# Order of the first loads, and layer 1's norm by transposing centred tokens, in a four-layer conditioned transformer

## The chip, the cores and the metric

The kernel runs on the 8 cores of one Trainium2 chip. Each core computes one of the 8 sequences of the batch, with no exchange between cores, and all load the same weights. The metric is the device time of one execution on the slowest core, in microseconds. The engines are TensorE (PE; PEld is its weight load), VectorE (DVE), ScalarE (ACT), GpSimd (POOL) and SyncE (SP).

## The reference

Input are tokens `x` (8, 128, 128), a conditioning vector of 128 per sequence, and a mask. Four layers of width 128 with 16 heads run one after the other. Layers 0, 2 and 3 are softmax attention and an MLP, each behind a norm that is scaled and shifted by the conditioning. Layer 1 is a linear attention:

```
# layer 0 (begin)
cond = jax.nn.silu(c) @ wc.T + bc          # six vectors: shift, scale, gate; shift, scale, gate
h = _ln(x) * (1.0 + sc1) + sh1
x = x + g1 * _gqa_attn(h, wq, wk, wv, wo)
...
# layer 1
xn = layer_norm(x, norm_g, norm_b)         # (x - mean) * rsqrt(var + 1e-5) * norm_g + norm_b
q = (xn @ Wq + bq).reshape(B, T, H, dh)
k = (xn @ Wk + bk).reshape(B, T, H, dh)
v = (xn @ Wv + bv).reshape(B, T, H, dh)
q = jax.nn.softmax(q, axis=-1)
k = jax.nn.softmax(k, axis=1)
ctx = jnp.einsum('bnhd,bnhl->bhdl', k, v)
y = jnp.einsum('bnhd,bhdl->bnhl', q, ctx).reshape(B, T, D)
scale, shift = jnp.split(jax.nn.silu(emb) @ emb_W + emb_b, 2, axis=-1)
h = layer_norm(y, sn_g, sn_b) * (1.0 + scale) + shift
x = x + gate_msa * (jax.nn.silu(h) @ out_W + out_b)
```

## The kernel before

Everything is float32 and stays in SBUF from the loads on. Tokens are a 128x128 tile with tokens on partitions. The five engines' programs are written out by hand, each in its own block, and tied by counting semaphores: the order of the code is the order of each queue. There is no scheduler.

**The head.** SP issues the eleven weight loads of `LOADS` (L304) and, behind the first, the tokens (L311). The first load is `shift0a` and `scale0a`, the second `q0`, `k0`, `v0`, the third the gates' weights; the fourth waits for the second's landing. ScalarE's queue issues the small vectors (`vec`, L393), the first 136 columns of the constants (L394: the identity for transposes and the head masks) and the gates' bias row (L396), and only then loads its SiLU table (L399 is the line of every table load). It makes `sil` = SiLU(c) over 128 columns (L464), loads the table with Exp and Ln, copies the identity to `ident_r` (L467) and spreads the four key heads' weights to sixteen, `k_spread` (L469). GpSimd fills constants (`ones`, `v_pad`, `head_ones`) and takes the root of norm 0a (`rstd`, L329, a power of -0.5). VectorE fills `gate_rows` and `rows` with zeros (L629, L630), then takes the statistics of the tokens (`bn`, L537) and makes `xhat` (L562). TensorE runs fillers (`keep_warm`, products of 128x512 with constants that nothing reads): six, then two that stand behind the wait for `sil`. Behind these come the conditioning product (`sil` with `w`, two float32 products of two passes each), the transpose of `xhat` (L711), the product of the gates' bias row (`gate_rows`, `ones`), and the first product of attention, `hT` with `k_spread`.

**A norm** comes in two forms. The plain form goes `bn` (statistics), `mv`, `base` = variance + 1e-5 (VectorE), `rstd` (GpSimd), `xhat` = (x - mean) * rstd, transpose on TensorE, and `hT` = turned * a + b on VectorE out of PSUM (L591). Layer 1's norm 1a is of this form, with a = `g1` and b = `b1`. Layer 2's and layer 3's attention norms are of another: `xhat` is only centred, or not even that, its transpose is copied by ScalarE (`xcT`, L454), TensorE spreads `rstd` over a bank by a product with the identity (`spread_roots`), and `hT` is the elementwise product of the two (L577). The scale is folded into the weights there, and the shift is a product of its own that runs earlier.

**Layer 1** begins behind the last product of layer 0's MLP: three products with the bias rows (`per_feature`, `per_column`), the conditioning product cond2a, two fillers, the transpose of 1a, the conditioning product cond1, then four products with `hT` (k, q, v, and q once more turned). VectorE takes the maxima, ScalarE `exp_kT`, TensorE transposes that (L924), and so on. `cnd` (L605) holds the results of the conditioning products and lets GpSimd make `mod_a` and `mod_b`; the product of `exp_k` overwrites their bank and waits for it.

## Time and profile before

| | us |
|---|---|
| median of 3 runs | 66.14 (65.91 to 66.52) |
| profiled execution | 65.29 |
| its span on the slowest core, core 7 | 63.5 |
| span of the fastest core, core 0 | 62.9 |
| busy: PE, PEld, ACT, DVE, POOL | 56.4, 41.4, 36.5, 27.4, 12.4 |

The span is from a core's first instruction to its last. The profiled execution is one run of its own, and what lies around the span in it is 1.79 us. TensorE's granted clock is 1.000 on all eight cores in this table's sense: nothing took it down. The clock's two levels of 1.2 and 2.4 GHz at the start of a program are read from the durations of like products. TensorE is busy for 89% of the span, with fillers and with float32 products of small tiles that mostly wait in a chain with the other engines, so the busy shares don't tell what binds; the chain of waits and the timeline do.

### The profile page before, as it was taken

The numbers are of one execution on the slowest core, as the hardware profiler recorded it, in microseconds if no ns is written. First come the engines' busy times: TensorE is split into PE (matmuls) and PEld (weight loads), VectorE is DVE, ScalarE is ACT, GpSimd is POOL, SyncE is SP. The second block draws the span as 40 slices with busy tenths as digits, with TensorE's granted clock in tenths as the row PEclk, the third lists the DMA queues.
The fourth block names the chain that finished last, engine by engine and source line by source line (L and its number), as shares of the span: only waits on it lengthen the run. The fifth ranks groups of instructions, "written<-read, shape, count | busy, mean of one in ns | idle before, by whom it ended". The sixth has DMA issues, their size and how long they took to land.

```text
span 63.5 us, 1337 instructions; the slowest of 8 cores (62.9 to 63.5 us)
## 1 busy us (share of the span) xinstructions
PE 56.4 (89%) x519; PEld 41.4 (65%) x519; DVE 27.4 (43%) x80; ACT 36.5 (57%) x85; POOL 12.4 (20%) x41
## 2 busy tenths in 40 slices
PE   5979999999999889969979999999989999968950
PEld 1228656988599467926754898889764596717940
DVE  2734688104623363553368931530028930123620
ACT  0596271969974638409434396967588096940810
POOL 6109107600050308030780000000300000030000
PEclk9999999999999999999999999999999999999999
DMA  0844487999980000000000000000000000000001
GB/s 0 191 66 151 55 287 218 259 334 259 329 314 30 0 0 0 5 0 5 10 0 0 0 0 0 10 0 0 0 0 0 0 0 0 10 0 0 0 0 41
DMA packets 2376, 4.09 MB, mean 64 GB/s; under 512 B 449, under 2 KB 1218, under 8 KB 2370
## 3 DMA queue, kind: packets, MB, share of 16 engines
q1 hardware_dynamic: 2016, 3.91, 21.1%
q10 hardware_dynamic: 290, 0.09, 0.6%
q8 instruction: 4, 0.07, 0.4%
q0 software_dynamic: 64, 0.01, 0.3%
q14 instruction: 2, 0.02, 0.1%
HBM read 3.94 MB, written 0.07 MB: 63 GB/s over the span
## 4 chain that ended last, share of the span: by engine, by line
PE 55%; issue 19%; ACT 9%; DVE 7%; POOL 3%; ACTq 2%; POOLq 1%; DVEq 0%
PE psum L689 52%; PE psum L711 3%; POOL rstd L329 3%; ACT L399 2%; ACT q_head L414 2%; DVE hT L591 1%; DVE xhat L562 1%; DVE bn L537 1%; POOLq L95 1%; ACTq L396 1%; ACT q_round L411 1%; ACT hs L494 1%; ACT exp_kT L483 1%; ACTq L394 1%; ACTq L393 1%
## 5 line engine op out<-in xcount | busy, mean ns | idle before, releaser
L399 ACT ACT_TABLE_LOAD x11 | 14.1, 1283 | 2.5 <-issue 2.3
L689 PE MATMUL psum<-const-bfloat16-1.0 128*128 128x512 bf16 x38 | 12.8, 431 | 1.2 <-PEq L1044 0.8
L329 POOL TENSOR_TENSOR rstd<-base,minus_half 128x1 f32<-128x1 f32 x6 | 3.4, 558 | 31.7 <-DVE base L530 22.4
L620 DVE TENSOR_REDUCE neg_max<-psum 128x4 fp32r<-128x512 f32 x12 | 7.5, 683 | 0.7 <-PE psum L689 0.7
L689 PEld LDWEIGHTS psum<-ident_r,neg_max 128*128 128x128 f32 x48 | 5.6, 190 | 2.1 <-DVE neg_max L620 1.5
L689 PEld LDWEIGHTS psum<-const-bfloat16-1.0 128*128 128x128 bf16 x38 | 3.9, 107 | 4.0 <-issue 1.8
L407 ACT ACTIVATE probsT<-psum 128x512 f32<-128x512 f32 x8 | 4.1, 603 | 3.6 <-PE psum L689 3.6
L689 PE MATMUL psum<-ident_r,neg_max 128*128 128x128 f32 x48 | 6.0, 277 | 0.0
L689 PE MATMUL psum<-hT,w 128*128 128x128 f32 x30 | 4.5, 285 | 0.2
L627 DVE TENSOR_TENSOR att<-psum,inv_sums 128x128 f32<-128x128 f32 x3 | 0.9, 291 | 8.2 <-PE psum L689 8.2
L689 PEld LDWEIGHTS psum<-hT,w 128*128 128x128 f32 x30 | 3.7, 191 | 0.9 <-DVE hT L591 0.9
L689 PE MATMUL psum<-q_head,k_full 32*128 32x512 f32 x24 | 3.9, 640 | 0.4
L689 PE MATMUL psum<-probsT,head_ones 128*32 128x128 f32 x96 | 4.0, 278 | 0.2 <-ACT probsT L407 0.2
L711 PE MATMUL psum<-const,xhat 128*128 128x128 f32 x7 | 2.3, 329 | 1.6 <-DVE xhat L562 0.9
L689 PE MATMUL psum<-probsT,v_pad 128*32 128x128 f32 x96 | 3.7, 273 | 0.0
L711 PEld LDWEIGHTS psum<-const,xhat 128*128 128x128 f32 x7 | 1.0, 146 | 4.0 <-DVE xhat L562 2.3
L407 ACT ACTIVATE probsT<-psum,mask_bias 128x512 f32<-128x512 f32 x4 | 2.4, 688 | 1.8 <-PE psum L689 1.8
L444 ACT ACTIVATE x<-psum 128x128 f32<-128x128 f32 x7 | 1.9, 274 | 2.2 <-PE psum L689 1.0
L689 PE MATMUL psum<-hT,w_mod 128*128 128x128 f32 x16 | 2.5, 291 | 0.7 <-DVE hT L577 0.7
L689 PE MATMUL psum<-x,const 128*128 128x128 f32 x14 | 3.1, 303 | 0.0
L537 DVE BATCH_NORM_STATS2 bn<-psum 128x6 f32<-128x128 f32 x4 | 1.2, 298 | 4.4 <-PE psum L689 4.4
L689 PEld LDWEIGHTS psum<-sil,w 128*128 128x128 f32 x16 | 2.7, 231 | 0.4 <-issue 0.3
(148 smaller groups left out, 102.1 us busy)
## 6 DMA issues: line engine op xcount, KB each, us to landing
w<-weights SPq DMA_DIRECT2D x3, 512.0 KB, 8.8
w<-weights SPq DMA_DIRECT2D x3, 256.0 KB, 4.4
w<-weights SPq DMA_DIRECT2D x2, 384.0 KB, 7.8
w<-weights SPq DMA_DIRECT2D x1, 320.0 KB, 4.2
w<-weights SPq DMA_DIRECT2D x1, 128.0 KB, 2.5
w<-weights SPq DMA_DIRECT2D x1, 96.0 KB, 4.0
const<-constants SPq DMA_DIRECT2D x1, 72.0 KB, 6.1
const<-constants ACTq DMA_DIRECT2D x1, 68.0 KB, 3.5
```

The source lines that it names most:

```text
L95: with ExitStack() as ctx:
L329: nc.gpsimd.tensor_tensor(rstd[:, :], base[:, :], minus_half[:, :], ALU.pow).then_inc(rstd_ready, 1)
L393: act.dma_start(vec[:, :], vec_in).then_inc(vec_loaded, 16)
L399: nc.scalar.preload_act_table_set(functions)
L407: nc.scalar.activation(probsT[:, r, :, :].rearrange("p i t -> p (i t)"), bank(4 + r, BANK), ACT.Exp, bias=masked)\
L414: nc.scalar.activation(q_head[:, i, :], bank(Q_BANK), ACT.Copy, scale=of_head(i, "of_head_scaled")).then_inc(q_head_ready[0], 1)
L444: nc.scalar.activation(x[:, :], bank(STREAM), ACT.Copy).then_inc(x_ready, 1)
L537: nc.vector.bn_stats(bn[:, :], stats_src).then_inc(stats_read, 1)
L620: nc.vector.tensor_reduce(neg_max[:, r, :], bank(r, BANK).rearrange("p (i k) -> p i k", i=NI), AX.X, ALU.max, negate=True)\
L627: nc.vector.tensor_tensor(att[:, :], bank(VALUE_BANK), inv_sums[:, :], ALU.mult).then_inc(att_ready, 1)
L689: return nc.tensor.matmul(out, lhsT, rhs, start=start, stop=stop)
L711: nc.tensor.transpose(bank(turn_bank(which)), xhat[:, :], ident).then_inc(turned, 1)
```

## The change

It moves the first DMAs and takes two fillers out, and it gives norm 1a the second form:

- SP issues the tokens first and then the loads.
- The constants' first columns are issued by GpSimd's queue, as its first instruction, not by ScalarE's.
- ScalarE loads its SiLU table behind the vectors' issue; the gate row's DMA stands behind the table load.
- The two fillers behind the wait for `sil` and the two ahead of transpose 1a are gone.
- Norm 1a: `xhat` is centred tokens, read from PSUM. ScalarE copies the transpose with the scale `g1` (a column) into `xcT`. TensorE spreads `rstd`. VectorE multiplies. The shift `b1` goes into four products of its own, broadcast over the columns, with k, q (two ways) and v.
- cond2a stands behind the spreading product, cond1 behind the four products with `hT`. The table with Exp is loaded ahead of the two copies on ScalarE, and the copy of x comes last.

```diff
--- before.py
+++ after.py
@@ -64,11 +64,12 @@
 GATED = (5, 6, 7, 0)
 FOLDED = [("2a", 3 * D), ("2m", F), ("3a", 3 * D)]
 ATTENTIONS = (0, 2, 3)
+SPREAD = ("1a", "2a", "2m", "3a")
 SUMS = [("out", 0), ("down", 0), ("out", 1), ("out", 2), ("down", 2), ("out", 3), ("down", 3)]
 
 
 
-IDLE = {("norm", 0, "a"): 0, ("norm", 0, "m"): 4, ("norm", 1, "a"): 2, ("norm", 1, "s"): 3, ("norm", 2, "a"): 0,
+IDLE = {("norm", 0, "a"): 0, ("norm", 0, "m"): 4, ("norm", 1, "s"): 3, ("norm", 2, "a"): 0,
         ("norm", 2, "m"): 2, ("norm", 3, "a"): 0, ("norm", 3, "m"): 5, ("modulate", 0, "a"): 0,
         ("modulate", 0, "m"): 1, ("modulate", 1, "s"): 2, ("modulate", 2, "a"): 2, ("modulate", 2, "m"): 1,
         ("modulate", 3, "m"): 0, "scores": 2, "sums": 2,
@@ -262,8 +263,11 @@
         def turn_bank(which):
             return 0 if which in ("0a", "2a", "3a") else 7
 
+        def spread_no(which):
+            return SPREAD.index(which) + 1
+
         def spread_bank(which):
-            return {"2a": 1, "2m": 6, "3a": 4}[which]
+            return {"1a": 2, "2a": 1, "2m": 6, "3a": 4}[which]
 
         def wait_weights(eng, name):
             eng.wait_ge(w_loaded[next(i for i, load in enumerate(LOADS) if name in dict(load))], 16)
@@ -305,10 +309,9 @@
 
         @block.sync
         def _(sp):
+            sp.dma_start(x[:, :], x_in).then_inc(x_loaded, 16)
             for i in range(len(LOADS)):
                 load(sp, i)
-                if i == 0:
-                    sp.dma_start(x[:, :], x_in).then_inc(x_loaded, 16)
                 if i == 2:
                     sp.wait_ge(w_loaded[1], 16)
                 if i == 5:
@@ -319,6 +322,7 @@
 
         @block.gpsimd
         def _(pool):
+            pool.dma_start(const[:, 0:EARLY], const_in[:, 0:EARLY]).then_inc(const_loaded, 16)
             nc.gpsimd.memset(minus_half[:, :], -0.5).then_inc(half_made, 1)
             nc.gpsimd.memset(ones[:, :], 1.0).then_inc(ones_made, 1)
             nc.gpsimd.memset(v_pad[:, :, :, :], 0.0).then_inc(v_zeroed, 1)
@@ -391,9 +395,6 @@
         @block.scalar
         def _(act):
             act.dma_start(vec[:, :], vec_in).then_inc(vec_loaded, 16)
-            act.dma_start(const[:, 0:EARLY], const_in[:, 0:EARLY]).then_inc(const_loaded, 16)
-            act.wait_ge(gate_rows_zeroed, 1)
-            act.dma_start(gate_rows[0:1, :], gate_rows_in).then_inc(gate_rows_loaded, 16)
             def table(functions):
 
                 nc.scalar.preload_act_table_set(functions)
@@ -437,7 +438,7 @@
                 elif norm[0] == "3":
                     act.wait_ge(sum_done, sum_no(kind, layer))
                     nc.scalar.activation(square[:, :], bank(STREAM), ACT.Square, accum_out=sum_sq[:, :]).then_inc(sum_sq_ready, 1)
-                elif norm == "2a":
+                elif norm in ("1a", "2a"):
                     act.wait_ge(xhat_ready, norm_no(norm))
                 else:
                     act.wait_ge(stats_read, norm_no(norm))
@@ -451,7 +452,8 @@
             def copy_turned(which):
 
                 act.wait_ge(turned, norm_no(which))
-                nc.scalar.activation(xcT[:, :], bank(turn_bank(which)), ACT.Copy).then_inc(xcT_ready, 1)
+                gain = vcol("g1") if which == "1a" else 1.0
+                nc.scalar.activation(xcT[:, :], bank(turn_bank(which)), ACT.Copy, scale=gain).then_inc(xcT_ready, 1)
 
             def gelu(layer):
                 m = (0, 2).index(layer)
@@ -460,6 +462,8 @@
                     nc.scalar.activation(hid[:, c, :], bank(c), ACT.Gelu, bias=vcol(f"bup{layer}", c)).then_inc(hid_ready, 1)
 
             table("silu_and_others")
+            act.wait_ge(gate_rows_zeroed, 1)
+            act.dma_start(gate_rows[0:1, :], gate_rows_in).then_inc(gate_rows_loaded, 16)
             act.wait_ge(vec_loaded, 16)
             nc.scalar.activation(sil[:, :], vcol("c").broadcast_to([128, D]), ACT.Silu).then_inc(sil_ready, 1)
             table("natural_log_exp_and_others")
@@ -475,8 +479,9 @@
             act.wait_ge(c_done, 1)
             nc.scalar.activation(c_b[:, :], bank(6), ACT.Copy).then_inc(c_copied, 1)
             gelu(0)
+            table("natural_log_exp_and_others")
+            copy_turned("1a")
             copy_x("down", 0, "1a")
-            table("natural_log_exp_and_others")
 
 
             act.wait_ge(max_k_ready, 1)
@@ -544,7 +549,7 @@
                         dve.wait_ge(std_ready, ACT_ROOTS.index(which) + 1)
                         nc.vector.reciprocal(rstd[:, :], std[:, :]).then_inc(inv_std_ready, 1)
                         return
-                    if which == "2a":
+                    if which in ("1a", "2a"):
                         link(nc.vector.bn_aggr(mv[:, :], bn[:, :]))
                         nc.vector.tensor_scalar(base[:, :], mv[:, 1:2], EPS, None, ALU.add).then_inc(var_ready, 1)
                         nc.vector.tensor_scalar(xhat[:, :], stats_src, mv[:, 0:1], None, ALU.subtract).then_inc(xhat_ready, 1)
@@ -567,13 +572,13 @@
                 normalise(which, bank(STREAM), x[:, :], sum_no(kind, layer))
 
             def modulate(which):
-                if which in MCOL:
+                if which in SPREAD:
                     if which == "2m":
                         dve.wait_ge(turned, norm_no(which))
                         link(nc.vector.tensor_copy(xcT[:, :], bank(turn_bank(which))))
                     else:
-                        dve.wait_ge(xcT_ready, ("2a", "3a").index(which) + 1)
-                    dve.wait_ge(spread, list(MCOL).index(which) + 1)
+                        dve.wait_ge(xcT_ready, ("1a", "2a", "3a").index(which) + 1)
+                    dve.wait_ge(spread, spread_no(which))
                     nc.vector.tensor_tensor(hT[:, :], bank(spread_bank(which)), xcT[:, :], ALU.mult).then_inc(hT_ready, 1)
                     return
                 n = NORMS.index(which)
@@ -583,10 +588,7 @@
                     dve.wait_ge(cond_done, 2)
                     nc.vector.tensor_tensor(mod_b[:, n:n + 1], bank(COND_BANK, 1, 0), vcol("bshift0m"), ALU.add)
                     link(nc.vector.tensor_scalar(mod_a[:, n:n + 1], bank(COND_BANK, 1, T), vcol("bscale0m"), 1.0, ALU.add, ALU.add))
-                if which == "1a":
-                    a, b = vcol("g1"), vcol("b1")
-                else:
-                    a, b = mod_a[:, n:n + 1], mod_b[:, n:n + 1]
+                a, b = mod_a[:, n:n + 1], mod_b[:, n:n + 1]
                 dve.wait_ge(turned, norm_no(which))
                 nc.vector.tensor_scalar(hT[:, :], bank(turn_bank(which)), a, b, ALU.mult, ALU.add).then_inc(hT_ready, 1)
 
@@ -897,7 +899,6 @@
 
             keep_warm(IDLE["start"], 7)
             pe.wait_ge(sil_ready, 1)
-            keep_warm(2, 7)
             wait_weights(pe, "shift0a")
             mm(bank(COND_BANK, T, 0), wcol("shift0a"), sil[:, :])
             mm(bank(COND_BANK, T, T), wcol("scale0a"), sil[:, :]).then_inc(cond_done, 1)
@@ -911,15 +912,21 @@
             per_feature(0, row("bk1"))
             per_column(1, row("bq1"))
             per_column(5, row("bv1"))
+            wait_weights(pe, "q1")
+            shift_b = vcol("b1").broadcast_to([D, T])
+            mm(bank(0), wcol("k1"), shift_b, start=False, stop=False)
+            mm(bank(1), shift_b, wcol("q1"), start=False, stop=False)
+            turn("1a", 0)
+            mm(bank(5), shift_b, wcol("v1"), start=False, stop=False)
+            mm(bank(3), wcol("q1"), shift_b, stop=False)
+            spread_roots("1a")
             condition(6, 2, "cond2a")
-            turn("1a", IDLE["norm", 1, "a"])
-            condition(6, 0, "cond1", last=True)
             pe.wait_ge(hT_ready, hT_no("1a"))
-            wait_weights(pe, "q1")
             mm(bank(0), wcol("k1"), hT[:, :], start=False).then_inc(lin_done, 1)
             mm(bank(1), hT[:, :], wcol("q1"), start=False).then_inc(lin_done, 1)
             mm(bank(5), hT[:, :], wcol("v1"), start=False).then_inc(lin_done, 1)
-            mm(bank(3), wcol("q1"), hT[:, :], stop=False)
+            mm(bank(3), wcol("q1"), hT[:, :], start=False, stop=False)
+            condition(6, 0, "cond1", last=True)
             pe.wait_ge(exp_kT_ready, 1)
             nc.tensor.transpose(bank(2), exp_kT[:, :], ident).then_inc(lin_done, 1)
             pe.wait_ge(max_q_ready, 1)
```

TensorE at the start, before: fillers, the conditioning product (`sil`, `w`), the transpose (`const`, `xhat`), the gates' bias product, and the first products of attention.

```order
L689 MATMUL psum<-const-bfloat16-1.0 128x512 x6
L689 MATMUL psum<-const-bfloat16-1.0 128x512 [waits sil_ready]
L689 MATMUL psum<-const-bfloat16-1.0 128x512
L689 MATMUL psum<-sil,w 128x128 [waits w_loaded0]
L689 MATMUL psum<-sil,w 128x128
L711 MATMUL psum<-const,xhat 128x128 [waits xhat_ready,const_loaded]
L689 MATMUL psum<-gate_rows,ones 128x256 [waits gate_rows_loaded,ones_made]
L689 MATMUL psum<-hT,k_spread 128x128 [waits k0_ready,w_loaded1,hT_ready]
L689 MATMUL psum<-hT,w 128x128
```

The same place after:

```order
L691 MATMUL psum<-const-bfloat16-1.0 128x512 x6
L691 MATMUL psum<-sil,w 128x128 [waits w_loaded0,sil_ready]
L691 MATMUL psum<-sil,w 128x128
L713 MATMUL psum<-const,xhat 128x128 [waits xhat_ready,const_loaded]
L691 MATMUL psum<-gate_rows,ones 128x256 [waits gate_rows_loaded,ones_made]
L691 MATMUL psum<-hT,k_spread 128x128 [waits k0_ready,w_loaded1,hT_ready]
L691 MATMUL psum<-hT,w 128x128
```

The two fillers that waited for `sil_ready` are gone, and the conditioning product takes that wait over.

ScalarE at the start, before, from its first instruction to the spreading of the key weights:

```order
L393 DMA vec<-vectors 128x39
L394 DMA const<-constants 128x136
L396 DMA gate_rows<-gate_bias_rows 1x256 [waits gate_rows_zeroed]
L399 ACT_TABLE_LOAD
L464 ACTIVATE sil<-vec 128x128 [waits vec_loaded]
L399 ACT_TABLE_LOAD
L467 ACTIVATE ident_r<-const 128x128 [waits const_loaded]
L469 ACTIVATE k_spread<-w 128x128 [waits w_loaded1]
```

And after:

```order
L397 DMA vec<-vectors 128x39
L400 ACT_TABLE_LOAD
L466 DMA gate_rows<-gate_bias_rows 1x256 [waits gate_rows_zeroed]
L468 ACTIVATE sil<-vec 128x128 [waits vec_loaded]
L400 ACT_TABLE_LOAD
L471 ACTIVATE ident_r<-const 128x128 [waits const_loaded]
L473 ACTIVATE k_spread<-w 128x128 [waits w_loaded1]
```

Of three DMAs ahead of the first table load one is left there, one is behind it, and the constants' is on GpSimd's queue.

TensorE from the bias products of layer 1 to the transpose of `exp_kT`, before (`vec`, `w` is cond2a; `sil`, `w` is cond1):

```order
L689 MATMUL psum<-ones,rows 128x128 [waits rows_loaded,ones_made]
L689 MATMUL psum<-rows,ones 128x128 x2
L689 MATMUL psum<-vec,w 128x128 [waits w_loaded6]
L689 MATMUL psum<-vec,w 128x128
L689 MATMUL psum<-const-bfloat16-1.0 128x512 x2
L711 MATMUL psum<-const,xhat 128x128 [waits xhat_ready]
L689 MATMUL psum<-sil,w 128x128 [waits w_loaded5]
L689 MATMUL psum<-sil,w 128x128
L689 MATMUL psum<-hT,w 128x128 [waits w_loaded5,hT_ready]
L689 MATMUL psum<-w,hT 128x128 x2
L689 MATMUL psum<-hT,w 128x128
L924 MATMUL psum<-const,exp_kT 128x128 [waits exp_kT_ready]
```

And after, from the first product behind the bias rows (`vec` with `w` and `w` with `vec` are the shift `b1` as far as the spreading product `const`, `rstd`; the pair behind it is cond2a):

```order
L691 MATMUL psum<-vec,w 128x128 [waits w_loaded5]
L691 MATMUL psum<-w,vec 128x128
L713 MATMUL psum<-const,xhat 128x128 [waits xhat_ready]
L691 MATMUL psum<-w,vec 128x128
L691 MATMUL psum<-vec,w 128x128
L691 MATMUL psum<-const,rstd 128x128 [waits rstd_ready]
L691 MATMUL psum<-vec,w 128x128 [waits w_loaded6]
L691 MATMUL psum<-vec,w 128x128
L691 MATMUL psum<-hT,w 128x128 [waits hT_ready]
L691 MATMUL psum<-w,hT 128x128 x2
L691 MATMUL psum<-hT,w 128x128
L691 MATMUL psum<-sil,w 128x128 [waits w_loaded5]
```

Two shift products stand ahead of the transpose and two behind it, the spreading product is new, and both conditioning products have moved back.

## Rows read from the trace of the kernel before

**Rows 1.** Spans of the cores: time from first to last instruction, mean granted clock.
```profile
core 0: 62.9 us, clock 1.000
...
core 7: 63.5 us, clock 1.000
```

**Rows 2.** Chain of waits, core 7, its start: start, duration, engine, tile, line.
```profile
0.73 0.41 ACTq L393
...
2.28 1.28 ACT L399
...
3.94 1.89 PE psum L689 x6
```

**Rows 3.** Timeline, core 7, 0 to 7 us: start, duration, engine, line, operation, tiles.
```profile
0.77 2.72 PE L689 MATMUL psum<-const-bfloat16-1.0 128*128 128x512 bf16 x6 [0.77 <-PEq L1044]
...
1.15 0.42 SPq L311 DMA_DIRECT2D x<-tokens  x1
...
1.40 1.34 DVE L630 MEMSET rows<- 128x1536 f32 x1 [0.27 <-issue]
...
1.66 0.59 ACTq L396 DMA_DIRECT2D gate_rows<-gate_bias_rows  x1
...
3.92 0.29 DVE L537 BATCH_NORM_STATS2 bn<-x 128x6 f32<-128x128 f32 x1 [1.19 <-DMA x<-tokens]
...
4.76 1.06 PE L689 MATMUL psum<-sil,w 128*128 128x128 f32 x4
...
5.28 0.35 DVE L562 TENSOR_SCALAR xhat<-x,mv,rstd 128x128 f32<-128x128 f32 x1 [0.67 <-POOL rstd L329]
5.68 0.31 ACT L469 ACTIVATE k_spread<-w 128x128 f32<-128x128 f32 x1 [0.18 <-DMA w<-weights]
...
5.78 0.45 PE L711 MATMUL psum<-const,xhat 128*128 128x128 f32 x1
...
6.01 0.77 PE L689 MATMUL psum<-gate_rows,ones 128*128 128x256 f32 x2
...
6.80 0.30 PEld L689 LDWEIGHTS psum<-hT,k_spread 128*128 128x128 f32 x2 [0.44 <-DVE hT L591]
```

**Rows 4.** Timeline of two other cores: core 0 first, then core 1.
```profile
6.29 0.30 PEld L689 LDWEIGHTS psum<-hT,k_spread 128*128 128x128 f32 x2 [0.68 <-DVE hT L591]
...
4.38 0.60 PE L689 MATMUL psum<-sil,w 128*128 128x128 f32 x4
```

**Rows 5.** DMA issues: queue, KB each, us to landing; core 7, the last row core 1.
```profile
w<-weights SPq DMA_DIRECT2D x1, 128.0 KB, 2.5
w<-weights SPq DMA_DIRECT2D x1, 96.0 KB, 4.0
...
const<-constants ACTq DMA_DIRECT2D x1, 68.0 KB, 3.5
x<-tokens SPq DMA_DIRECT2D x1, 64.0 KB, 2.7
...
vec<-vectors ACTq DMA_DIRECT2D x1, 19.5 KB, 2.7
...
mask_i<-mask POOLq DMA_DIRECT2D x1, 0.5 KB, 5.6
```

**Rows 6.** Timeline, core 7, layer 1's norm to the transpose of `exp_kT`.
```profile
19.82 0.30 DVE L537 BATCH_NORM_STATS2 bn<-psum 128x6 f32<-128x128 f32 x1 [1.92 <-PE psum L689]
...
20.18 0.53 PEld L689 LDWEIGHTS psum<-vec,w 128*128 128x128 f32 x4
...
22.43 0.30 PEld L689 LDWEIGHTS psum<-hT,w 128*128 128x128 f32 x2 [0.25 <-DVE hT L591]
...
23.79 0.14 PEld L924 LDWEIGHTS psum<-const,exp_kT 128*128 128x128 f32 x1 [0.40 <-ACT exp_kT L483]
```

**Rows 7.** Timeline, core 7, layer 2's norm, statistics and first weight load.
```profile
29.73 0.30 DVE L537 BATCH_NORM_STATS2 bn<-psum 128x6 f32<-128x128 f32 x1 [1.06 <-PE psum L689]
...
32.05 0.52 PEld L689 LDWEIGHTS psum<-hT,w_mod 128*128 128x128 f32 x4 [0.64 <-DVE hT L577]
```

## The prediction

> **What bounds the kernel now.** I read the cores first, then the chain of waits of the slowest core, then its timeline, and last the landings. The profiled execution took 65.29 us, 1.79 more than the slowest core's span of 63.5. The eight spans lie between 62.9 and 63.5 [rows 1]. The reader is to see that this spread arises in the first 7 us: core 7 starts the first product of layer 0's attention (the weight load that reads `hT` and `k_spread`) at 6.80 and ends at 63.5, core 0 starts it at 6.29 and ends at 62.9 [rows 1, 3, 4]. The rest takes 56.7 on the one and 56.6 on the other. So the head passes through to the end one for one, and the figure to forecast is the start of that product on the slowest core.
>
> On core 7 the chain goes through ScalarE's first table load, which starts at 2.28 because the DMA issues on ScalarE's queue come ahead of it, then SiLU, then TensorE for 1.89 us [rows 2]. Those 1.89 us are two fillers of 128x512 and the four passes of layer 0's conditioning product. Beside it runs the tokens' norm: statistics at 3.92, as soon as the tokens land, `xhat` from 5.28, transpose from 5.78 [rows 3]. The norm ends at 5.63 and the conditioning product at 5.82, so the two are nearly level and both must shrink.
>
> **Tokens first.** Their issue moves from 1.15 to 0.73, where the chain has the first DMA of ScalarE's queue and SP issues its first too [rows 2, 3]. With the same 2.7 us to landing [rows 5] everything of the norm comes 0.42 earlier: statistics 3.50, `xhat` 4.86 to 5.21. Price: shift0a's weights (128 KB) are issued second, at 1.15, and with the 2.5 to 2.7 of [rows 5] they land at 3.65 to 3.85 instead of 0.73 + 2.5 = 3.2. The third load (q0, k0, v0) keeps its issue at 1.62 and its landing at 5.6 (4.0 us, rows 5), as the same bytes stand ahead of it.
>
> **Table first, fillers gone.** ScalarE's table load follows the vector's issue, at about 1.18, and ends at 2.46; it was hidden under nothing before. SiLU then waits for the vectors, 0.73 + 2.7 = 3.43, not for the table's end at 2.28 + 1.28 = 3.56 [rows 2]: 0.13 gained. The two fillers behind SiLU go, so the conditioning product starts at about 3.9 (weights 3.85) where it started at 4.76. At core 7's 1.06 us [rows 3] it ends at 4.96 instead of 5.82. That path gains 0.86 and drops behind the norm.
>
> **Sum of the head.** Late now is the norm: `xhat` 5.21, transpose 5.25 to 5.70 (0.45, rows 3), `hT` and its handover as before, 6.80 - 6.23 = 0.57 after the transpose's end, so 6.27. Two other inputs stand close by. `k_spread` needs the third load, unchanged at 5.68 to 5.99 [rows 3]. The product with `gate_rows` stands in TensorE's queue between the transpose and the first product. It starts 0.23 after the transpose and takes 0.77 on core 7 [rows 3], so it is through at 5.25 + 0.23 + 0.77 = 6.25. I take 6.3 for the later of the three: the head gains **0.50**.
>
> The gate rows' DMA is moved behind the table load. If ScalarE's queue issues it while the table loads, it goes out at 1.2, earlier than 1.66 [rows 3]; if it waits for the end, at 2.48. No row shows when it lands. The nearest are the two other loads of ScalarE's queue, 2.7 and 3.5 us [rows 5]. So it lands between 1.2 + 2.7 = 3.9 and 2.48 + 3.5 = 6.0. At 5.4 or earlier it costs nothing. At 6.0 the product ends at 6.8 with its 0.77, and the head gains nothing. I take no cost, since the vectors' load is the nearest in size and gives 2.48 + 2.7 = 5.2 at the latest.
>
> **Constants through GpSimd's queue.** No transfer goes through it this early. The bounds are the 2.7 us of the small load beside it and the 5.6 us of the mask on core 1, which does use this queue, behind another DMA and in full traffic [rows 5]. Issued at 0.73 the constants land between 3.4 and 6.3. They are wanted by ScalarE when its second table load ends (3.43 + 0.38 for SiLU, which is 3.94 less 3.56, + 1.28 = 5.09, rows 2) and by the transpose at 5.25. Up to there they cost nothing. I take their own 3.5 on ScalarE's queue [rows 5], which gives 4.2, because in size and in traffic that row is nearest. GpSimd's fills start later by one issue, and the root, the first thing that waits for them, is wanted at about 4.3, so that too is covered.
>
> The Trainium skill ("SBUF — State Buffer", section "Who interferes with whom") says that a DMA issued by GpSimd needs GpSimd to write descriptors and that a VectorE operation in a two-port mode locks it out. Its list of such operations has copies and tensor_scalar, and no trace here shows a DMA of this queue beside one. By that rule the time is 65.5 as in the sum if VectorE's fill is not among them, and 66.5 if it is, which is the first rival below.
>
> **Layer 1's norm.** Before, from the statistics (19.82) to the first weight load with `hT` (22.43) there are 2.61 us [rows 6]: root, then `xhat`, then transpose, then `hT` in a row. Layer 2's norm already has the new form, and there the same stretch is 32.05 - 29.73 = 2.32 [rows 7]. The ceiling of the gain is 0.29. Less is left, because TensorE has more between the transpose and the product that spreads the root: layer 2 has one filler there, layer 1 now has two float32 products, four passes. Four such loads span 0.53 [rows 6], so about 0.43 of queue against the filler's 0.21. That is 0.2 later, and the spreading product then sets `hT`, not ScalarE's scaled copy beside it. The gain left is 0.1. The conditioning product cond1 (four passes) moves from the gap ahead of `hT` to behind the four products with `hT`, ahead of the transpose of `exp_kT`, which started at 23.79, 1.36 after the first load [rows 6]. Eight passes and cond1's four need 12 x 0.11 = 1.32: it just fits, or costs up to 0.1. `cnd` comes later by cond1's passes and is wanted only by the product of `exp_k`, which has that transpose and a copy ahead of it. The table load moved ahead of the copies (1.28, rows 2) runs under the statistics, the root and the transpose. I take **0.10**, between -0.1 and 0.29.
>
> **Result.** 0.50 + 0.10 = 0.60: span 62.9, execution 64.7. The runs' median stands 1.3% above the profiled execution, so 66.14 x 64.69 / 65.29 = **65.5**. By the bounds of the known terms (head 0 to 0.6 plus what the tokens may land sooner with nothing ahead of them, 0.3) it lies between 64.9 and 66.2 (layer 1 between -0.1 and 0.29).
>
> **Rivals.**
> 1. The constants are late. VectorE's fill of `rows` runs from 1.40 for 1.34 us [rows 3], just as GpSimd prepares the DMA. If it holds GpSimd off until 2.74, the constants land at 2.74 + 3.5 = 6.2. The transpose then runs 6.25 to 6.70, and with the same 0.57 the first product starts at 7.27, 0.47 late; net of layer 1, 66.14 + 0.37 = 66.5. It matters from a landing at 5.25 on, and beyond 5.78, where the transpose stood, the head's gain is gone. For it: nothing was ever issued there so early. Against it: GpSimd's own fills ran beside VectorE's without stretching. Late gate rows give a weaker form, 66.0. Together 17%.
> 2. The clock rises late, the case that ends on the slower side. Core 7's six fillers take 2.72 us, 1.2 GHz, and its conditioning product still runs at that level (1.06), while core 1's takes 0.60, which is 2.4 GHz [rows 3, 4]. The rise comes on different cores between about 4 and 6.3, and the change takes the two fillers behind SiLU (4.76 - 3.94 = 0.82 us of matmul) out of what stands ahead of it. If on one core the rise is then missed until the scores are through, the products from 6.3 to 10 run at half rate: four projections, the gates and the first scores, some 1.2 to 1.5 us of added work on the path, net +0.8: 66.9. It decides from the first core that misses, since the slowest core is the time. Against it: in the trace of before it came on every one of the eight cores ahead of the first product, and the six fillers, the conditioning product and the gates' product stay. 10%.
> 3. The gain is larger: the tokens, with nothing ahead, land in 2.4 us, the gates' product runs at 2.4 GHz, and layer 1 gives its 0.29. Head 0.65, sum 0.9: 65.2. `k_spread` at 5.99 forbids much more. 23%.
>
> The forecast has 50%. The range 64.9 to 66.5 takes in the first and third rival and leaves out the second and a little at the lower end. A measurement of this kernel can tell about 1% (0.66 us) from no change, and the forecast lies just inside that, so chances split near it. Faster: a little under half of the forecast's 50 and most of rival 3, 0.43. Slower by over 1%: rival 2 and the tail of rival 1, 0.12. The rest, 0.45, is within 1%.
>
> **What would show it.** Statistics on the slowest core at 3.5 or before; the second table load ending near 5.0; conditioning product from 3.9; first product with `k_spread` near 6.3 on the slowest core; 2.5 us from layer 1's statistics to its first product; the rest unchanged at 56.6 less that. Wrong would be a transpose of layer 0 that waits for the constants, a gates' product that waits for its DMA, or 128x512 scores at half rate after 7 us.

## The result: slower by 1.6%, where 1% faster was forecast

| | before | after |
|---|---|---|
| median of 11 runs each, us | 66.14 (65.19 to 66.66) | 66.79 (66.18 to 66.91) |
| profiled execution, us | 65.29 | 66.62 |
| its span, slowest core | 63.5 (core 7) | 64.8 (core 4) |

The ratio after to before, 1.0158 with a 95% interval of 1.0115 to 1.0200, is that of undisturbed runs alone, which sets aside many runs of before (20 of the 36 taken beside the experiments), so it and the ratios below stand above those of the medians (here 1.010). The profiled execution of before, 65.29, is near the fastest of its runs (65.19). The spans of after's fastest and slowest core, against [rows 1]:

```profile
core 3: 62.8 us, clock 1.000
core 4: 64.8 us, clock 1.000
```

The other six lie between. Eight spans that lay within 0.6 us now lie within 2.0, so something differs from core to core. I cut each core's span at three starts: the first product of attention (weight load of `hT` and `k_spread`), the next statistics, and layer 1's and the following ones. Core 4 after against core 7 before, whose rows for the second cut come first:

```profile
15.19 0.30 DVE L537 BATCH_NORM_STATS2 bn<-psum 128x6 f32<-128x128 f32 x1 [0.68 <-PE psum L689]
...
26.54 0.29 DVE L537 BATCH_NORM_STATS2 bn<-y 128x6 f32<-128x128 f32 x1
```

The timeline of after, core 4 (start, duration, engine, line, operation, tiles), answers to [rows 3]:

```profile
0.77 2.72 PE L691 MATMUL psum<-const-bfloat16-1.0 128*128 128x512 bf16 x6 [0.77 <-PEq L1051]
...
1.17 1.28 ACT L400 ACT_TABLE_LOAD   x1 [1.17 <-PEq L1051]
1.21 0.49 ACTq L466 DMA_DIRECT2D gate_rows<-gate_bias_rows  x1
1.25 0.78 POOL L325 DMA_DIRECT2D const<-constants  x1 [0.81 <-POOLq L1051]
1.40 1.34 DVE L632 MEMSET rows<- 128x1536 f32 x1 [0.27 <-issue]
...
2.02 0.12 POOL L326 MEMSET minus_half<- 128x1 f32 x1
...
3.09 0.29 DVE L542 BATCH_NORM_STATS2 bn<-x 128x6 f32<-128x128 f32 x1 [0.36 <-DMA x<-tokens]
3.25 0.31 ACT L468 ACTIVATE sil<-vec 128x128 f32<-128x128 f32 x1 [0.80 <-DMA vec<-vectors]
...
4.47 0.34 DVE L567 TENSOR_SCALAR xhat<-x,mv,rstd 128x128 f32<-128x128 f32 x1 [0.68 <-POOL rstd L333]
...
4.85 1.19 PE L691 MATMUL psum<-sil,w 128*128 128x128 f32 x4 [1.37 <-DMA w<-weights]
...
5.84 0.42 PE L713 MATMUL psum<-const,xhat 128*128 128x128 f32 x1
...
6.05 1.06 PE L691 MATMUL psum<-gate_rows,ones 128*128 128x256 f32 x2
...
6.94 0.50 PEld L691 LDWEIGHTS psum<-hT,k_spread 128*128 128x128 f32 x2 [0.55 <-DVE hT L593]
...
8.38 1.06 PE L691 MATMUL psum<-w,sil 128*128 128x256 f32 x2
```

`xhat` is ready at 4.81, 0.82 earlier than before (5.63), and then nothing can use it: TensorE's queue holds the conditioning product first, and that waits for its weights. Later, in the same timeline of core 4:

```profile
16.69 0.30 DVE L542 BATCH_NORM_STATS2 bn<-psum 128x6 f32<-128x128 f32 x1 [0.68 <-PE psum L691]
...
27.91 0.29 DVE L542 BATCH_NORM_STATS2 bn<-y 128x6 f32<-128x128 f32 x1
```

The cuts add up, from the rows of [rows 3, 6], these, and 21.31 for layer 1's statistics of after:

| stretch | before, core 7 | after, core 4 | difference |
|---|---|---|---|
| start to first product | 6.80 | 6.94 | +0.14 |
| to layer 0's second statistics (attention) | 8.39 | 9.75 | +1.36 |
| to layer 1's statistics (MLP) | 4.63 | 4.62 | 0 |
| layer 1, to its second statistics | 6.72 | 6.60 | -0.12 |
| the rest | 37.0 | 36.9 | -0.1 (rounding) |

So there are two losses: the head's forecast 0.50 was not gained, and attention lost 1.36. The attention stretch is 8.38 to 8.39 us on all eight cores before. After it is that on two cores (1 and 3) and 8.90 to 9.75 on six. Core 3's timeline shows what the two cores have:

```profile
4.65 0.68 PE L691 MATMUL psum<-sil,w 128*128 128x128 f32 x4 [1.16 <-DMA w<-weights]
...
6.23 0.30 PEld L691 LDWEIGHTS psum<-hT,k_spread 128*128 128x128 f32 x2 [0.68 <-DVE hT L593]
...
7.01 0.60 PE L691 MATMUL psum<-w,sil 128*128 128x256 f32 x2
```

The same products take 1.06 us on core 4 and 0.60 on core 3: 1.2 GHz against 2.4 GHz. Core 4 is still at the lower level for the product of `w` and `sil` at 8.38. Its chain of waits has the first weights' load in it, which the chain of before did not [rows 2]:

```profile
1.16 3.56 DMA w<-weights
...
4.85 1.19 PE psum L691 x4
...
6.26 5.34 PE psum L691 x19
```

The landings of after, core 4 (KB, us from issue to landing), against [rows 5]: first weights 3.6 for 2.5, constants 4.1 for 3.5, tokens 2.3 for 2.7.

```profile
w<-weights SPq DMA_DIRECT2D x1, 128.0 KB, 3.6
...
const<-constants POOLq DMA_DIRECT2D x1, 68.0 KB, 4.1
x<-tokens SPq DMA_DIRECT2D x1, 64.0 KB, 2.3
```

What the DMA engines moved from 0 to 8 us, in slices of 0.2 us, before (core 7):

```profile
GB/s 0 0 0 0 0 0 0 0 20 72 176 326 282 328 243 74 12 17 23 15 71 113 143 143 224 196 301 307 113 41 0 0 0 17 44 15 50 51 119 247
```

and after (core 4), the busy tenths above the rates:

```profile
DMA  0000000003979996003999955878711001236955
GB/s 0 0 0 0 0 0 0 0 10 109 265 126 138 159 100 44 0 0 118 260 197 188 119 77 174 200 296 312 279 55 42 0 1 5 13 51 52 115 115 192
```

Both have a burst from 1.6 to 3.2 us, a pause, and a second burst. The first one summed (rate times 0.2) moved 304 KB before and 190 KB after, with the engines busy for 7 to 9 tenths at 126 to 159 GB/s. The tokens are 512-byte rows that now go first; that this is why the burst moves less is my reading, not shown. What isn't in the first burst waits for the second.

Layer 1, core 4 of after, answers to [rows 6]:

```profile
21.31 0.30 DVE L542 BATCH_NORM_STATS2 bn<-psum 128x6 f32<-128x128 f32 x1 [1.92 <-PE psum L691]
...
22.95 0.39 PE L691 MATMUL psum<-const,rstd 128*128 128x128 f32 x2
...
23.78 0.30 PEld L691 LDWEIGHTS psum<-hT,w 128*128 128x128 f32 x2 [0.20 <-DVE hT L582]
...
25.14 0.14 PEld L931 LDWEIGHTS psum<-const,exp_kT 128*128 128x128 f32 x1
```

From the statistics to the first weight load it is 2.47 us (forecast 2.5), and from there to the transpose of `exp_kT` 1.36, as before: cond1 fits.

### The profile page after: what moved, and what is told of

The parts are those of the page before. It is cut to its first block, busy times and chain, and to the rows that moved or that the text cites. A ratio compares the mean times of both kernels' runs of the same rounds, so it can differ in the third digit from the quotient of the medians.

```text
span 64.8 us, 1345 instructions; the slowest of 8 cores (62.8 to 64.8 us)
## 1 busy us (share of the span) xinstructions
PE 57.2 (88%) x520; PEld 43.4 (67%) x525; DVE 27.2 (42%) x80; ACT 36.8 (57%) x86; POOL 13.1 (20%) x42
## 4 chain that ended last, share of the span: by engine, by line
PE 61%; issue 18%; DMA 5%; ACT 4%; DVE 4%; POOL 2%; POOLq 1%; SPq 1%; DVEq 0%
PE psum L691 59%; DMA w<-weights 5%; PE psum L713 3%; POOL rstd L333 2%; POOLq L96 1%; ACT q_head L415 1%; ACT hs L499 1%; DVE hT L593 1%; ACT square L440 1%; SPq L312 1%; DVE xhat L567 1%; DVE bn L542 0%; DVE hT L582 0%; DVE y L663 0%; DVE xhat L540 0%
## 5 line engine op out<-in xcount | busy, mean ns | idle before, releaser
L691 PE MATMUL psum<-const-bfloat16-1.0 128*128 128x512 bf16 x29 | 9.5, 430 | 0.8 <-PEq L1051 0.8
L691 PE MATMUL psum<-q_head,k_full 32*128 32x512 f32 x24 | 4.8, 759 | 0.2
L691 PE MATMUL psum<-sil,w 128*128 128x128 f32 x16 | 3.0, 320 | 1.4 <-DMA w<-weights 1.4
L691 PE MATMUL psum<-k_head,q_round 32*128 32x512 f32 x12 | 3.0, 644 | 0.1
```

What stands on the lines that cost most here:

```text
L691: return nc.tensor.matmul(out, lhsT, rhs, start=start, stop=stop)
```

## The experiments

All came with the kernel before on the same chip. "Start" is that of the conditioning product, "first" that of the first product of attention, over the eight cores of the profiled execution; "late" counts the cores whose attention stretch is longer than 8.41 us. Each row's start, first and late are of one execution. Three of the late cores (one each of fillers_back, tokens_first and const_on_act, at 8.68, 8.48 and 8.73) are so not by the clock: their product of `w` with `sil` waits for the gates' weights.

| run | median us | ratio (95%) | start | first | late |
|---|---|---|---|---|---|
| before | 66.14 | | 4.38-4.76 | 6.29-6.80 | 0 |
| after | 66.79 | 1.0158 (1.0115-1.0200) | 4.48-5.16 | 6.23-7.08 | 6 |
| fillers_back | 66.56 | 1.0104 (1.0011-1.0198) | 4.56-5.28 | 6.57-7.41 | 4 |
| layer1_only | 66.08 | 1.0008 (0.9934-1.0082) | 4.38-4.88 | 6.19-7.66 | 1 |
| head_only | 67.06 | 1.0177 (1.0086-1.0268) | 4.63-5.78 | 6.72-7.87 | 8 |
| weights_first | 66.84 | 1.0119 (0.9992-1.0245) | 3.55-4.56 | 6.29-7.57 | 7 |
| const_on_act | 67.47 | 1.0275 (1.0105-1.0445) | 3.77-5.69 | 5.89-7.71 | 8 |
| const_pool_only | 66.60 | 1.0136 (1.0011-1.0261) | 4.04-5.07 | 6.41-7.50 | 2 |
| more_fillers | 65.64 | 0.9967 (0.9921-1.0012) | 5.11-5.43 | 6.75-7.25 | 0 |
| tokens_first | 66.61 | 1.0171 (1.0039-1.0303) | 4.38-5.61 | 6.02-7.39 | 2 |
| no_fillers | 66.84 | 1.0133 (1.0029-1.0237) | 3.87-3.93 | 6.21-7.38 | 5 |
| eight_first | 65.51 | 0.9951 (0.9858-1.0044) | 4.04-4.14 | 6.16-7.31 | 1 |
| eight_first_layer1 | 65.19 | 0.9925 (0.9863-0.9987) | 3.93-4.14 | 6.18-6.73 | 0 |
| tokens_on_act | 68.13 | 1.0375 (1.0311-1.0439) | 4.13-5.20 | 7.52-8.32 | 7 |

### The halves of the change

**layer1_only**: before, with layer 1's new norm alone.

> The kernel before with layer 1's norm in its new form alone; the head with its DMAs, table and fillers is that of before. From layer 1's statistics to those of its second norm the kernel before takes 6.72 us and the changed one 6.60. Theory: this part gives its 0.12 us and nothing else moves, span 63.3, ratio 0.998. Rival: it shares in the loss, by the shift products or by cond1 ahead of the transpose; then the ratio is over 1.

**head_only**: before, with the edits of the head alone.

> The kernel before with the change of the head alone (tokens first, constants on GpSimd's queue, table ahead of the gate row's DMA, no fillers behind SiLU); layer 1's norm is that of before. Theory: all of the loss is here, so it is slower than before by what the change was, plus the 0.12 of layer 1: ratio 1.016 to 1.02, first product at 6.6 to 7.1, attention of layer 0 over 9 us on most cores. Rival: the loss is partly in layer 1, then the ratio is nearer to 1.01.

The loss is the head's. Layer 1 takes 6.59 to 6.61 us with the new norm and 6.72 to 6.74 without, on every core of both; 0.12 is too little for the times to tell, and the ratio can't be told from one. head_only shows a second way to lose the clock. On core 0 it is up for the conditioning product and the first product of attention, and down again for the product of `w` with `sil`:

```profile
5.54 0.68 PE L688 MATMUL psum<-sil,w 128*128 128x128 f32 x4 [2.05 <-DMA w<-weights]
...
7.12 0.49 PE L688 MATMUL psum<-hT,k_spread 128*128 128x128 f32 x2 [0.35 <-DVE hT L590]
...
8.19 1.06 PE L688 MATMUL psum<-w,sil 128*128 128x256 f32 x2
```

So it was up and fell again between 7.4 and 8.2, on a core that had stood still for 2.05 us behind the fillers. Core 3 of this run, three cores of const_on_act, core 0 of no_fillers and core 6 of fillers_back, among others, show the same; the six late cores of after show the plain late rise.

### The two fillers

**fillers_back**: after, with the two fillers behind SiLU again.

```diff
             pe.wait_ge(sil_ready, 1)
+            keep_warm(2, 7)
             wait_weights(pe, "shift0a")
```

> The changed kernel with the two fillers of 128x512 put back behind the wait for SiLU; all else of the change stays. My theory has two parts: (a) layer 0's attention, from the first product that reads k_spread to the statistics of the next norm, took 8.4 us on all cores before and 8.4 on two and 9.1 to 9.75 on six cores after, because the fillers are missing from the gap in which TensorE now waits and the clock stays at 1.2 GHz; (b) the first weights land at 4.3 to 5.0 instead of 3.2. If (a) holds and the two fillers suffice, that stretch is 8.4 again on nearly all cores and the first product starts as late as in the changed kernel (6.6 to 7.1, since the fillers fit into the wait for the weights): span 63.3 to 63.5, time near 66.0, ratio to before 0.995 to 1.0. Rival: the clock follows the late weights alone, since a gap of over a microsecond stays in any case; then the stretch stays above 9 on most cores and the ratio stays near 1.015.

**no_fillers**: before, without them.

```diff
             pe.wait_ge(sil_ready, 1)
-            keep_warm(2, 7)
             wait_weights(pe, "shift0a")
```

> The kernel before without the two fillers behind the wait for SiLU and nothing else. Here the weights are in at 3.2, so the conditioning product starts at 3.9 and TensorE's gap behind the six fillers is 0.6 us as before. My prediction took 0.86 us for this path and no loss. Theory of the clock: the product ends at 5.0, then TensorE has little until the tokens' transpose at 5.2 to 5.8 and the clock comes late on some cores, attention over 8.4 there: ratio 1.0 to 1.01. Rival (the prediction's): the clock comes as before and, the norm being late, it changes little: ratio 0.995 to 1.0.

This edit by itself turns the clock on most cores. Five of eight are late (8.94 to 9.45) with nothing else changed. The conditioning product starts at 3.9, the 0.8 us earlier that the prediction took, and nothing comes of it, since the norm's tokens are unchanged. Core 2 of no_fillers:

```profile
3.87 1.23 PE L689 MATMUL psum<-sil,w 128*128 128x128 f32 x4 [0.38 <-ACT sil L464]
...
8.28 1.06 PE L689 MATMUL psum<-w,sil 128*128 128x256 f32 x2
9.27 0.66 PE L689 MATMUL psum<-k_head,q_round 32*128 32x512 f32 x2
```

and core 7 of the same execution, at 2.4 GHz from the conditioning product on:

```profile
3.92 0.71 PE L689 MATMUL psum<-sil,w 128*128 128x128 f32 x4 [0.44 <-ACT sil L464]
...
7.47 0.60 PE L689 MATMUL psum<-w,sil 128*128 128x256 f32 x2
```

On core 2 the rise comes in the first scores. fillers_back shows the other half. With the fillers again three cores still lose the clock (9.22 to 9.35), and TensorE now idles behind them, for weights that land at 4.5 to 5.2. That this idling is the reason is argued here; more_fillers, below, bears it out. Its time can't be told from after's.

**more_fillers**: after, with ten fillers at the start for six.

```diff
-        "context": 1, "start": 6}
+        "context": 1, "start": 10}
```

> The changed kernel with ten fillers of 128x512 at the start instead of six, all ahead of the wait for SiLU; nothing else. At 1.2 GHz they last from 0.77 to about 5.0, so TensorE has no gap until the first weights land. Theory of the clock: it is at 2.4 GHz ahead of the first product on all eight cores, layer 0's attention takes 8.4 us everywhere, the slowest core ends with its first product (6.6 to 7.1) plus 56.6 = 63.2 to 63.7, ratio near 1.0. Rival: the slow attention has another cause (bank or semaphore waits of the new order); then it stays above 9 on most cores and the ratio near 1.015.

Ten fillers reach to 5.19 and close the gap. On the slowest core (core 6) the conditioning product is still at 1.2 GHz, and the product of `w` with `sil` is at 2.4:

```profile
0.77 4.42 PE L691 MATMUL psum<-const-bfloat16-1.0 128*128 128x512 bf16 x10 [0.77 <-PEq L1051]
...
5.18 1.17 PE L691 MATMUL psum<-sil,w 128*128 128x128 f32 x4
...
7.25 0.30 PEld L691 LDWEIGHTS psum<-hT,k_spread 128*128 128x128 f32 x2 [0.76 <-DVE hT L593]
...
8.02 0.60 PE L691 MATMUL psum<-w,sil 128*128 128x256 f32 x2
```

No core is late, and the time falls by 1.9% of after's (0.9967 / 1.0158; by the medians 1.7%), though the first product starts no earlier. That is the price of the clock, measured without touching a DMA. What is left, 6.75 to 7.25 for the first product against 6.29 to 6.80 before, is the late landings' (and, at 5.11 to 5.43, the ten fillers' own) price of about 0.45.

The spans of all runs, eight per run, rest this on more than one execution each. A span of 64.0 us or more, where the longest of before's profile is 63.5, is had by 44 of 288 in the runs of before taken beside the experiments and 12 of 80 of layer1_only, but 17 of 32 of no_fillers, 11 of 32 of fillers_back, 26 of 32 of head_only and 55 of 88 of after; and by 4 of 80 of more_fillers and 4 of 80 of the two versions with eight fillers (below). So before isn't free of it either: in 20 of its 36 runs the slowest core stands at 64.4 to 66.1. No trace of these runs was kept. The nearest is layer1_only, whose head is that of before: its core 0 has an attention stretch of 9.16 with the product of `w` with `sil` at 1.06 us, and its core 7 has its tokens late instead (statistics at 4.93). Both end over 64.

### The order of the loads

**tokens_first**: before, with the tokens' issue first and nothing else.

> The kernel before with the tokens ahead of the first weights in SP's queue and nothing else: constants, table, gate row and the fillers behind SiLU as before. Theory A: the tokens land 0.5 us or more earlier (2.6 to 3.1), the weights at 3.6 to 4.0, still behind the end of the two fillers (4.8), so the norm gains and the conditioning product does not: first product near 6.5, ratio 0.995 to 1.0. Theory B (the order of tokens and weights is what delays the weights): they land after 4.3 here too, and the first product is at 6.8 or later.

The tokens land at 2.6 to 3.2. The first weights land at 3.6, 3.6 and 4.0 on three cores and at 5.0 to 5.6 on five, with nothing in between. Where they are late, the conditioning product and all behind it are. This single edit reproduces the head's miss, with the fillers in place.

**weights_first**: after, with the weights ahead of the tokens again.

```diff
-            sp.dma_start(x[:, :], x_in).then_inc(x_loaded, 16)
             for i in range(len(LOADS)):
                 load(sp, i)
+                if i == 0:
+                    sp.dma_start(x[:, :], x_in).then_inc(x_loaded, 16)
```

> The changed kernel with the first weights ahead of the tokens again in SP's queue; constants on GpSimd's queue, table first, no fillers behind SiLU stay. Theory: the weights land near 3.2 again, the conditioning product starts near 3.6, TensorE's gap behind the six fillers shrinks from some 1.5 us to 0.3, the clock comes on most cores as before (attention 8.4), and the norm is late at the tokens' landing of 3.4 to 4.0: first product 6.1 to 6.6, span 62.9 to 63.2, ratio 0.99. Rival 1: the constants on GpSimd's queue are what holds the first weights, then they land after 4 here too. Rival 2: it is the missing fillers, not the gap: attention stays above 9 and the ratio above 1.01.

The weights land at 3.0 to 4.0 and the conditioning product starts up to 0.9 earlier, and the time stays. Its second rival came: without the fillers seven cores are late (8.87 to 9.46) though the weights are early, which alone is 0.5 to 1.1 us. In the head, the constants through GpSimd's queue are next (core 2 of weights_first; the transpose's own wait):

```profile
6.52 0.18 PEld L714 LDWEIGHTS psum<-const,xhat 128*128 128x128 f32 x1 [1.56 <-DMA const<-constants]
```

**const_pool_only**: before, with the constants through GpSimd's queue.

> The kernel before with the constants moved to GpSimd's queue and nothing else: weights first, tokens second, the gate row's DMA ahead of the table load, fillers kept, layer 1's norm of before. Theory A: the constants land at 5.0 to 6.2, as in all kernels with them on that queue, the transpose of the tokens waits for them, the first product starts at 6.6 to 7.2 and the ratio is 1.00 to 1.01, less where the fillers behind SiLU bring the clock up in time. Theory B: nothing changes, the constants land before 4.7, ratio 1.0.

They land at 5.3 to 6.2 and hold the transpose on the slow cores, as the first rival had it. Its price there was 0.47 us, 0.7%; measured are 1.4% with an interval from 0.1 to 2.6, which holds it. In the full change this is masked: its constants land at 5.0 to 5.5, and on the slow cores the conditioning product, behind the late weights, is through only at 5.7 to 6.2.

**const_on_act**: after, with the constants on ScalarE's queue behind the vectors.

> The changed kernel with one edit undone: the constants' first columns are issued on ScalarE's queue, right behind the vectors, ahead of the table load. With them on GpSimd's queue they landed at 5.1 to 5.5 (profile of the changed kernel) where they had landed at 3.5 to 4.7, and the first weights at 4.3 to 5.0. Theory A (the constants' descriptors on GpSimd's queue hold back the weights that share the 16 engines): here the weights land near 3.7 to 4.0, the constants before 4.7, the conditioning product starts near 4.0, TensorE's gap shrinks from 1.5 us to 0.7, first product at 6.1 to 6.5, ratio 0.99 to 1.0. Theory B (the weights are late because the tokens go first): they land after 4.3 as in the changed kernel, the clock stays low on most cores and the ratio stays near 1.015.

Its theory, that GpSimd's transfer held the weights up, falls. The weights land at 3.6 and 4.0 on two cores and at 5.0 to 5.6 on six, and the time is no better. Its interval overlaps after's, so that it is worse isn't shown.

**tokens_on_act**: the best kernel (below), with the tokens first on ScalarE's queue and the constants behind the table load.

> As the kernel with eight fillers first and layer 1's new norm, but the tokens are the first DMA of ScalarE's queue and the weights the first of SP's; vectors second, then the table load, with the constants and the gate row behind it. In every trace so far the DMAs move 190 to 280 KB between 1.6 and 3.2 us, then next to nothing until about 4.0, then the rest; what is not among the first lands after 4.5. Theory (the lull decides, not the order in one queue): tokens, weights and vectors are 212 KB and all land by 3.6, the norm starts at 3.2 to 3.6, the first product is bound by the key weights at 5.9 to 6.3: span 62.6 to 63.0, ratio 0.985. Rival: with three loads at once one of them misses the first burst; it lands after 4.5 on several cores and the ratio is 1.0 or above.

The weights come early (3.1 to 3.6), but the constants, issued at 1.68, land at 6.6 to 7.4 and the transpose waits for them. Core 3:

```profile
1.68 0.42 ACTq L464 DMA_DIRECT2D const<-constants  x1
...
7.20 0.18 PEld L713 LDWEIGHTS psum<-const,xhat 128*128 128x128 f32 x1 [1.33 <-DMA const<-constants]
```

So the constants take 4.9 to 5.7 us, and the pause alone doesn't explain that. (The expectation's 190 to 280 KB for the first burst is low: on core 7 of before it was 304.) In each of these orders the weights or the constants land after 4.5 on most cores. None brings all of the head's loads in early.

### Is it competition, or the pause?

**hold_loads**: tokens_first, with SP's later loads held until the first weights have landed.

```diff
                 load(sp, i)
+                if i == 0:
+                    sp.wait_ge(w_loaded[0], 16)
```

> The kernel before with the tokens first in SP's queue, and SP waits for the first weights' landing before it issues any later load; the constants on ScalarE's queue are not held. A look at landings only; its time is worse anyway, since the key weights come late. Theory 1 (later loads take the engines from the first weights): they land at 3.3 to 4.0 on all cores, where they landed at 3.6 to 5.6 with the tokens first. Theory 2 (a pause of the DMAs between 3.2 and 4 us catches them, whatever is queued behind): they land after 4.5 on most cores here too.

**hold_all**: hold_loads, with the constants and the gate row held as well.

```diff
             act.dma_start(vec[:, :], vec_in).then_inc(vec_loaded, 16)
+            wait_weights(act, "shift0a")
             act.dma_start(const[:, 0:EARLY], const_in[:, 0:EARLY]).then_inc(const_loaded, 16)
```

> As hold_loads, and ScalarE's queue also waits for the first weights before it issues the constants and the gate row. Only tokens, weights and vectors (212 KB) are then under way. Theory 1: the weights land at 3.2 to 3.8 on all cores, sooner than in hold_loads if the constants took a share. Theory 2: they land after 4.5 on most cores.

One execution each, for the landings; their times (68.85 and 70.05) hold the delay of all other loads. The first weights land at 4.5 to 5.5 in the one and at 4.8 to 5.6 in the other, on all eight cores, with 212 KB under way in the second: no sooner than with everything behind them. Core 6 of hold_all:

```profile
GB/s 0 0 0 0 0 0 0 0 18 75 256 156 133 174 46 0 0 0 0 0 0 72 123 10 0 15 5 0 29 2 0 0 0 4 35 104 128 133 219 333
...
w<-weights SPq DMA_DIRECT2D x1, 128.0 KB, 4.4
```

The burst ends at 3.0 after some 170 KB, nothing moves until 4.2, and the last 40 KB come then. So the loads queued behind on the same core aren't the cause. What stops the transfers isn't shown, and the other seven cores load at the same moment in every run.

### A version that beats both

**eight_first** and **eight_first_layer1**: before, with eight fillers at the start and none behind SiLU; the second with layer 1's new norm too.

```diff
-        "context": 1, "start": 6}
+        "context": 1, "start": 8}
...
             pe.wait_ge(sil_ready, 1)
-            keep_warm(2, 7)
```

> The kernel before with only the fillers changed: eight ahead of the wait for SiLU, none behind. Theory: as the run with layer 1's norm, 0.12 us longer: ratio 0.992 to 0.995, attention of layer 0 8.4 us on all cores. Rival: the gain of the other run is all layer 1's; then this one is at 1.0.

> The kernel before (weights first, tokens second, constants and gate row on ScalarE's queue ahead of the table) with layer 1's norm in its new form, and with the eight fillers of the start all ahead of the wait for SiLU instead of six ahead and two behind. Theory: weights land near 3.2, tokens 3.4 to 4.0; the fillers end at 4.2, the conditioning product starts there instead of 4.7 and the norm sets the first product, 6.3 to 6.8; the clock is up on all cores by the first scores (attention 8.4), layer 1 takes 6.60: span 62.9 to 63.2 on every core, ratio 0.99. Rival: the eight fillers delay the conditioning product or the clock is late as before; ratio 1.0.

The same two fillers, placed where TensorE waits for SiLU anyway. The slowest core (core 5) of eight_first_layer1:

```profile
0.77 3.30 PE L692 MATMUL psum<-const-bfloat16-1.0 128*128 128x512 bf16 x8 [0.77 <-PEq L1052]
...
3.93 0.71 PE L692 MATMUL psum<-sil,w 128*128 128x128 f32 x4
4.00 0.29 DVE L543 BATCH_NORM_STATS2 bn<-x 128x6 f32<-128x128 f32 x1 [1.27 <-DMA x<-tokens]
...
6.73 0.30 PEld L692 LDWEIGHTS psum<-hT,k_spread 128*128 128x128 f32 x2 [0.48 <-DVE hT L594]
```

The conditioning product starts as early as in no_fillers and the clock is up with it. By the ratio it is 0.7% under before, the interval just clear of one; eight_first alone can't be told from before by its own. The head is bound by the tokens here: with them at 3.99 the first product is at 6.73.

## Why the prediction was wrong

**Tokens first.** The tokens themselves came sooner than forecast (statistics at 2.65 to 3.09 for 3.50). The step that failed is "they land at 3.65 to 3.85": the first weights landed at 4.3 to 5.0. I carried the 2.5 to 2.7 us of [rows 5] over to a transfer with another one ahead of it. Landings aren't issue plus a constant here. They belong to one burst or the next, and the rates of the DMA engines in the trace of before showed the pause at 3.2 to 4.0 already; I didn't read that row. tokens_first shows the step alone, and hold_all that the loads behind it aren't the reason. What is left is a first burst that moves less and the pause behind it; why is open.

**Table first, fillers gone.** SiLU came at 2.8 to 3.3, better than the 3.43 taken. The 0.86 of the conditioning product did not come, as it waited for its weights and started at 4.5 to 5.2 (3.9 forecast). no_fillers shows that with the weights early that term is right, and worth nothing without the tokens.

**The clock**, rival 2. The sum put this term at nothing, and that is the second step that failed. The rival's time, 66.9, is what came (66.79), at a chance of 10%. Its mechanism is the shown one: products of attention at half rate on six cores, priced at 1.2 to 1.5 us on the worst and measured at 1.36. That its time fits as well is in part luck. It counts on the head's gain of 0.50, which did not come; the profiled executions differ by 1.33 us, where it has 0.8, and the medians by only 0.65, as many runs of before have a long core too. What was wrong is the weight: I held that "in the trace of before it came on every one of the eight cores ahead of the first product" and that enough stays. That was one execution, near the fastest. Over the runs beside the experiments, 20 of 36 of before have a core at 64.4 or more; the 1.3% between the profiled execution and the runs' median, which the prediction used as a plain factor, may be just this (no trace shows it). The margin is thin, and two edits ate at it: the fillers (no_fillers: five cores late) and the gap until the weights land. By the Trainium skill ("TensorE: Matmul & The Clock Gate", section "Part 1: The HAM clock gate") the penalty of the ramp is below 1% of a typical kernel's span; here its difference alone is 1.9%, and the measurement decides.

**Gate rows.** Right. ScalarE's queue issued the DMA at 1.21 beside the running table load, and it cost nothing. **Constants.** 5.1 to 5.5 lies inside the bounds 3.4 to 6.3 and above the 4.2 taken; in const_pool_only that is rival 1, with its price inside the interval. Its reason isn't borne out. If VectorE's fill locked GpSimd out, as "SBUF — State Buffer" in the Trainium skill, "Who interferes with whom", has it for VectorE operations in a two-port mode, GpSimd could not write until 2.74. But GpSimd is through with its DMA at 2.03 and fills `minus_half` at 2.02, in the middle of the fill of 1.40 to 2.74, and constants from ScalarE's queue were as late on six of eight cores (5.2 to 5.7) in const_on_act. No run isolates the writing of the descriptors itself.

**Layer 1.** Right: 0.12 for 0.10, with cond1 just fitting.

By the terms: the head +0.14 for -0.50, the clock +1.36 for 0, layer 1 -0.12 for -0.10; together +1.38 of span for -0.60; 1.3 was measured (63.5 to 64.8).

## What to carry to other kernels

Ahead of an early chain of small products, put the fillers where the engine idles unconditionally, and count by the slowest core how long it then stands still: a product that is removed because it "does nothing" may be what raises the clock. Before moving a load, read the DMA rate by slice; if it has a pause, ask which load the new order pushes past it, as that one paid over 1 us here and not its own length. And one profiled execution can be a lucky one: look at the spans of all cores in all runs before calling a margin safe.

## What the runs showed of the hardware

- The DMA engines move little from about 3.2 us of the program on: 12 to 23 GB/s until 4.0 on core 7 of before, nothing until 3.6 on core 4 of after, nothing from 3.0 to 4.2 on a core with 212 KB in all. The length differs by core and order. Whether it is the start of the program or the end of the first transfers that sets this isn't known. That 512-byte rows fill the first burst with fewer bytes (190 KB for 304) fits the rows, and no run varied the row size.
- A DMA issue on ScalarE's queue (1.21, 0.49 us) runs beside a table load (1.17 to 2.45).
- A late rise of TensorE's clock costs a core 0.5 to 1.4 us here (attention 8.90 to 9.75 for 8.39), and a clock that was up can fall again (head_only, core 0: 2.4 GHz at 5.54 and 7.12, 1.2 GHz at 8.19). The cores of one execution differ in it with the same program and nearly the same times.
